# Looser lags in an attention loop, and PSUM operands and a new order of work in a selective-scan loop

**Profiler page.** The page is one execution under the profiler, slowest core; times in us unless marked ns, Lnnn a source line. Parts: engine busy times, 40 slices in busy tenths (PEclk is TensorE's granted clock), DMA queues, the critical chain, the costliest instruction groups (busy, mean ns, idle before and its releaser), DMA issues. The chain is left out here.

```text
span 24972.6 us, 307792 instructions
## 1 busy us (share of the span) xinstructions
PE 21144.1 (85%) x65258; PEld 7273.4 (29%) x65258; DVE 21917.4 (88%) x14636; ACT 16895.6 (68%) x33153; POOL 21083.8 (84%) x11431
## 2 busy tenths in 40 slices
PE   7777777788888888888888888888888888888888
PEld 3333333222222222222222222222222222222223
DVE  5555555799999999999999999999999999999994
ACT  3433333577777777777777777777777777777776
POOL 3333333699999999999999999999999999999994
PEclk8988888888888888888888888888888888888888
DMA  0000000477777777777777777777777777777774
GB/s 26 22 16 18 18 18 18 101 154 153 155 153 153 153 153 155 154 154 153 154 153 154 154 154 154 154 153 153 154 154 153 155 154 154 153 153 154 154 154 132
DMA packets 2053029, 3205.43 MB, mean 128 GB/s; under 512 B 318984, under 2 KB 2044104, under 8 KB 2044240
## 3 DMA queue, kind: packets, MB, share of 16 engines
q1 hardware_dynamic: 2050896, 3182.72, 58.7%
HBM read 1402.39 MB, written 131.24 MB: 61 GB/s over the span
## 5 line engine op out<-in xcount | busy, mean ns | idle before, releaser
L1329 DVE TENSOR_TENSOR_SCAN hb<-ex,hb 128x898 f32<-128x898 f32 x7168 | 14183.3, 2012 | 422.4 <-ACT ex L1087 415.6
L1281 POOL TENSOR_TENSOR prod<-hb,wb 128x896 f32<-128x896 f32 x7168 | 13880.3, 1955 | 727.2 <-DVE hb L1329 341.0
L1087 ACT ACTIVATE ex<-wb,A 128x448 f32<-128x448 f32 x14340 | 8544.9, 629 | 3877.7 <-DVE hb L1329 3817.0
L1294 POOL TENSOR_TENSOR hb<-wb 128x896 f32<-128x896 f32 x2688 | 5608.5, 2086 | 0.0
L910 PE MATMUL y_ps<-prod,sum_n 128*32 128x448 f32 x28704 | 3678.4, 589 | 1589.5 <-POOL prod L1281 1575.8
L1339 DVE TENSOR_TENSOR hb<-wb,d_ps 128x1792 f32<-128x1792 f32 (+1 forms) x2689 | 4525.9, 1683 | 32.1 <-PE d_ps L895 30.5
L895 PE MATMUL d_ps<-bcs,sel_b 32*128 32x448 f32 x5378 | 3058.2, 651 | 684.1 <-DVE hb L1339 664.9
L611 POOL TENSOR_TENSOR acc<-acc,ring 128x448 f32<-128x448 f32 (+1 forms) x1288 | 1512.6, 1174 | 1806.4 <-ACT ring L553 1786.4
L650 DVE TENSOR_TENSOR tmax<-tmax,ring 128x448 f32<-128x448 f32 x1288 | 1329.9, 1033 | 1354.2 <-ACT ring L549 1324.8
L553 ACT ACTIVATE ring<-ring 128x448 f32<-128x448 f32 x1400 | 791.6, 575 | 1937.7 <-DVE ring L660 1937.7
L910 PEld LDWEIGHTS y_ps<-prod,sum_n 128*32 128x32 f32 x28704 | 590.6, 110 | 4466.8 <-POOL prod L1281 2893.8
(11 more groups left out here) (173 smaller groups left out, 23387.9 us busy)
## 6 DMA issues: line engine op xcount, KB each, us to landing
wb<-st SPq DMA_DIRECT2D x14368, 112.0 KB, 2.3
wb<-scratch_bc SPq DMA_DIRECT2D x3588, 336.0 KB, 5.8
scratch_bc<-bcs SPq DMA_DIRECT2D x898, 56.0 KB, 6.6
xc_pad<-scratch_xn SPq DMA_DIRECT2D x34, 841.0 KB, 10.3
xc_pad<-scratch_xn SPq DMA_DIRECT2D x34, 840.8 KB, 14.4
xg<-in_x SPq DMA_DIRECT2D x9, 3136.0 KB, 10.2
scratch_xn<-xnp SPq DMA_DIRECT2D x58, 464.0 KB, 3.3
xs<-scratch_xn SPq DMA_DIRECT2D x231, 116.0 KB, 2.6
```

Of the source, the lines that this page charges most:

```text
L1087: ins = act.activation(ex[:, s % 2, 512 * i + 63 * (1 - i):512 * i + 63 * (1 - i) + CH], wb[:, T.par(off), DL + g, :], ACT.Exp, scale=A[:, ...
L1281: pool.tensor_tensor(prod[:, s % 4, :, :], state(k)[:, g:g + 2, :], wb[:, T.par(), CN + k:CN + k + 1, :].to_broadcast([P, 2, CH]), ALU.mult)\
L1294: pool.tensor_tensor(state(k)[:, g:g + 2, :], wb[:, T.par(), DU + g:DU + g + 2, :], wb[:, T.par(), b:b + 1, :].to_broadcast([P, 2, CH]), A ...
L1329: dve.tensor_tensor_scan(o, a, o, 0.0, ALU.mult, ALU.add).then_inc(h_s, 1)
```

**Starting point.**

| what | value |
|---|---|
| device time, median of 3 | 24977.26 us |
| profiled execution | 24974.58 us |
| its span in the trace | 24972.6 us |
| granted TensorE clock, mean | 0.878 |
| PE busy | 21144.1 us, 85% |
| DVE busy | 21917.4 us, 88% |
| ACT busy | 16895.6 us, 68% |
| POOL busy | 21083.8 us, 84% |
| first convolution copy of the second layer starts at | 4560.9 us |

**Task.**

```
scores = einsum('bdn,bdm->bnm', theta, phi) * DI ** -0.5
p = softmax(scores, axis=-1)
t = einsum('bdm,bnm->bdn', g, p)                 # then a 1x1 conv, a scale and + x

x = silu(conv3x3(x @ in_W) + conv_b)             # layer 2, per branch
xs = stack([x0, x1, reverse(x0), reverse(x1)])   # row order, column order, and both reversed
dts, B, C = split(xs . x_proj_W)                 # R = 4, N = 16, N = 16
delta = softplus(dts . dt_W + dt_b)
h = h * exp(delta * A) + (delta * u) * B         # over 3136 positions, 16 states of 128 channels
y = sum_n(h * C) + xs * Ds                       # the four directions are summed
y = layernorm(y) @ out_W
```

**Patch.** In attention the three lags become 30, 32 and 34 steps and the ring gets two more slots. ScalarE copies a tile before it takes the exponential of an older one. VectorE takes each maximum one step later, straight from the PSUM buffer and not from the ring, the first tile of a chunk too; the PSUM buffer is free once both the copy and the maximum are done.

In the second layer the convolution stays in PSUM (M) and ScalarE no longer copies it to SBUF with its bias; VectorE adds the bias and multiplies by the sigmoid in one operation that reads M, after scan 2. The norm's factor is written into M by ScalarE, and VectorE reads it from there. TensorE makes delta's sums ahead of the product for B and C, and the product for z behind the B spread and the first y sum. ScalarE's list is reordered with it.

```diff
-SUB_LAG, EX_LAG, AV_LAG = 29, 30, 32
-RING = 38
+SUB_LAG, EX_LAG, AV_LAG = 30, 32, 34
+RING = 40
 # TensorE, attention
                     pe.wait_ge(cp_s, done(TILES, b, i - 3))
+                    pe.wait_ge(mx_s, done(TILES, b, i - 3))
...
-                        if m == 3 and 0 < c <= NC:
+                        if m == 4 and 0 < c <= NC:
                             maxima_spread(b, c - 1)
 # ScalarE, attention
+                        if i < TILES:
+                            keep(b, i)
                         if 0 <= i - EX_LAG < TILES:
                             exponential(b, i - EX_LAG)
-                        if i < TILES:
-                            keep(b, i)
 # VectorE, attention
-                        dve.tensor_tensor(tmax[:, c % 2, :], slot(i - 1), slot(i), ALU.max).then_inc(mx_s, 1)
+                        dve.tensor_copy(tmax[:, c % 2, :], pp[:, i % 3, 0:CH]).then_inc(mx_s, 1)
...
-                        dve.tensor_tensor(tmax[:, c % 2, :], tmax[:, c % 2, :], slot(i), ALU.max).then_inc(mx_s, 1)
+                        dve.tensor_tensor(tmax[:, c % 2, :], tmax[:, c % 2, :], pp[:, i % 3, 0:CH], ALU.max)\
+                           .then_inc(mx_s, 1)
...
-                        if i < TILES:
-                            largest(b, i)
-                        if m == 2 and 0 < c <= NC:
+                        if 0 < i <= TILES:
+                            largest(b, i - 1)
+                        if m == 3 and 0 < c <= NC:
                             maxima(b * NC + c - 1)
 # TensorE, second layer: a buffer M is free after x_s and l_yn, not after cv_e and l_ln
                     spread_b(T, 0, 2)
+                    prep_delta(T, 2)
                     m_read(T)
                     prep_bc(T, 2)
-                    prep_delta(T, 2)
+                    spread_b(T, 1, 0)
+                    sum_states(T, 0, 0)
                     pe.wait_ge(bc_f, done(1, T.t(2)))
                     x_made(T)
                     prep_z(T, 3)
-                    spread_b(T, 1, 0)
-                    sum_states(T, 0, 0)
 # ScalarE, second layer
-                    act.activation(xN[:, at], M, ACT.Identity, bias=col("conv_b")).then_inc(cv_u, 1)
                     act.activation(sg[:], M, ACT.Exp, bias=neg_conv_b[:], scale=-1.0).then_inc(cv_e, 1)
...
-                    act.activation(yrs[:], yrs[:], ACT.Exp, scale=-0.5).then_inc(l_rs, 1)
+                    act.activation(M, yrs[:], ACT.Exp, scale=-0.5).then_inc(l_rs, 1)
...
                     prep_ln(T, 2)
+                    if T.was(2):
+                        sigmoid(v0 + NC + T.c_was)
                     decay(T, 0, 3)
                     carry(T, 0)
-                    prep_bc(T, 2)
-                    if T.was(2):
-                        sigmoid(v0 + NC + T.c_was)
...
                     decay(T, 0, 4)
+                    prep_delta(T, 2)
                     add_y(T, -1)
-                    prep_delta(T, 2)
+                    prep_bc(T, 2)
                     decay(T, 0, 5)
                     carry(T, 1)
+                    decay(T, 0, 6)
                     prep_z(T, 3)
-                    decay(T, 0, 6)
 # VectorE, second layer
-                    dve.tensor_tensor(xN[:, at], xN[:, at], sg[:], ALU.mult).then_inc(x_s, 1)
+                    dve.scalar_tensor_tensor(xN[:, at], M, col("conv_b"), sg[:], ALU.add, ALU.mult).then_inc(x_s, 1)
...
-                    dve.tensor_tensor(yc[:, at], yc[:, at], yrs[:], ALU.mult).then_inc(l_yn, 1)
+                    dve.tensor_tensor(yc[:, at], yc[:, at], M, ALU.mult).then_inc(l_yn, 1)
...
                     scan(T, 2)
+                    if T.was(2):
+                        silu(v_was + NC, T.c_was)
                     scan_input(T, 0, 2)
                     scan(T, 3)
                     scan(T, 4)
                     prep_du(T, 2)
-                    if T.was(2):
-                        silu(v_was + NC, T.c_was)
```

More of the change, by code:

```diff
@@ L177, in build @@
             cp_s = rated("cp_s", TILES)
-            mx_s = rated("mx_s", (NM - 1) * NC)
+            mx_s = rated("mx_s", TILES)
             mt_mm = rated("mt_mm", 2)
@@ L233, in build @@
             cv_mm = rated("cv_mm", 1)
-            cv_u = rated("cv_u", 1)
             cv_e = rated("cv_e", 1)
@@ L451, in maxima_turned @@
                     g = b * NC + c
-                    pe.wait_ge(mx_s, done((NM - 1) * NC, b, added(c, NM - 1)))
+                    pe.wait_ge(mx_s, done(TILES, b, c * NM + NM - 1))
                     pe.wait_ge(ln_s, done_two(g - 2))
@@ L518, in _ @@
                             pe.wait_ge(a_load, 16 * b + 32)
-                            pe.wait_ge(cp_s, done(TILES, b, TILES - 1))
+                            pe.wait_ge(mx_s, done(TILES, b, TILES - 1))
                         if 0 <= i - TILES < 2 * NC:
@@ L640, in largest @@
                     c, m = divmod(i, NM)
-                    n = (NM - 1) * NC
+                    dve.wait_ge(cp_s, done(TILES, b, i))
                     if m == 0:
-                        return
-                    dve.wait_ge(cp_s, done(TILES, b, i))
-                    if m == 1:
                         dve.wait_ge(mt_mm, done_two(b * NC + c - 2))
-                        dve.tensor_tensor(tmax[:, c % 2, :], slot(i - 1), slot(i), ALU.max).then_inc(mx_s, 1)
+                        dve.tensor_copy(tmax[:, c % 2, :], pp[:, i % 3, 0:CH]).then_inc(mx_s, 1)
                     else:
-                        dve.wait_ge(mx_s, done(n, b, added(c, m - 1)))
-                        dve.tensor_tensor(tmax[:, c % 2, :], tmax[:, c % 2, :], slot(i), ALU.max).then_inc(mx_s, 1)
+                        dve.wait_ge(mx_s, done(TILES, b, i - 1))
+                        dve.tensor_tensor(tmax[:, c % 2, :], tmax[:, c % 2, :], pp[:, i % 3, 0:CH], ALU.max)\
+                           .then_inc(mx_s, 1)
                 def maxima(g):
@@ L951, in conv @@
                             m_free(T)
-                            pe.wait_ge(cv_e, done(1, v - 1))
+                            pe.wait_ge(x_s, done(1, v - 1))
                         dy, dx = j % 3, 0 if j < 3 else 2
@@ L966, in tail_var @@
                     m_free(T)
-                    pe.wait_ge(l_ln, done(1, v - 1))
+                    pe.wait_ge(l_yn, done(1, v - 1))
                     pe.wait_ge(l_sq, done(1, v))
@@ L986, in m_read @@
                     if T.i == 1:
-                        pe.wait_ge(l_ln, done(1, v + c - 1))
+                        pe.wait_ge(l_yn, done(1, v + c - 1))
                         pe.wait_ge(l_yc, done(1, v + (NC - 1)))
                     if T.i == 2:
-                        pe.wait_ge(cv_e, done(1, v + NC + c - 1))
-                        pe.wait_ge(l_ln, done(1, v + (NC - 1)))
+                        pe.wait_ge(x_s, done(1, v + NC + c - 1))
+                        pe.wait_ge(l_yn, done(1, v + (NC - 1)))
                     if T.i == 3:
                         pe.wait_ge(l_bo, done(1, v + c - 1))
-                        pe.wait_ge(cv_e, done(1, v + NC + (NC - 1)))
+                        pe.wait_ge(x_s, done(1, v + NC + (NC - 1)))
                 def x_made(T):
@@ L1038, in _ @@
                     conv(c, c, range(6))
-                pe.wait_ge(cv_e, done(1, NC - 1))
                 pe.wait_ge(x_s, done(1, NC - 1))
@@ L1071, in _ @@
                     tail_var(c + UNITS * NC)
-                pe.wait_ge(l_ln, done(1, UNITS * NC + (NC - 1)))
+                pe.wait_ge(l_yn, done(1, UNITS * NC + (NC - 1)))
                 for c in range(NC):
@@ L1143, in conv @@
                 def conv(v, c):
-                    at = bass.ds(c * CH, CH)
                     act.wait_ge(cv_mm, done(1, v))
                     act.wait_ge(x_s, done(1, v - 1))
-                    passing(act, "act")
-                    act.activation(xN[:, at], M, ACT.Identity, bias=col("conv_b")).then_inc(cv_u, 1)
                     act.activation(sg[:], M, ACT.Exp, bias=neg_conv_b[:], scale=-1.0).then_inc(cv_e, 1)
```

**Outcome.** New time over old: 0.9582, so faster.

The changed kernel takes 23926.97 us (median of 4 runs, 23924.76 to 23930.81) against 24969.92 us for the kernel before on the same chip: a ratio of 0.9582, 95% interval 0.9565 to 0.9599, or 1043 us less. The profiled execution took 23924.76 us, its span is 23922.9 us and its mean granted clock 0.907.

A forecast was written before the change was run, and what follows sets the result against it. Attention was taken as bound by a loop of latencies, then TensorE; the second layer by nearly full VectorE and GpSimd. 24977 - 810 (attention) - 350 (second layer) = 23820 us, range 23500 to 24200.

The forecast's parts named there:

- 810 us saved in attention: Attention: some 145 steps of each of 8 images, each 0.7 us shorter, save 810 us.
- 350 us saved in the second layer: Second layer: GpSimd lets perhaps half to two thirds of VectorE's 620 us through, taken as 350 us.
- the ring of waits: Attention: copy about 0.5 us, maximum 1.10, subtraction 0.61, exponential 0.58, then the next copy; 3.0 us a tile.
- The size of the new step: Attention: TensorE binds at 2.0 us a tile plus each chunk's small products, taken as 2.3 us a step.
- Silu and the norm: Second layer, VectorE: silu from 1.63 to 0.61 us, norm from 0.97 to 0.61, 310 us over 224 turns each.
- 620 us: Second layer: the amount of which GpSimd was to let perhaps half to two thirds through.
- the new order would take away part of the decay waits: Second layer: the order removes part of VectorE's 344.5 us idle for late decays; no separate size given.
- GpSimd's floor: Second layer: GpSimd idles only 499.2 of 16000 us, so no turn falls much below 21.5 us.
- strongest way to a slower time: Second layer: M held, B and C later; late DMA costs 1.5 us a turn, 1340 us, about 25500; slower 0.04.

**Why the prediction was right in total and wrong in both its terms.**

The forecast was 23820 us, made of 810 us saved in attention and 350 us saved in the second layer. The kernel takes 23927 us, made of 1418 us saved before the first scan and 369 us lost after it. The total came out by luck: the two misses, 608 and 719 us, nearly cancel. The main cause of the gain is that the ring of waits in attention was opened; the second layer took 369 us back. The largest cause of that is that ScalarE's copy of the last y sum was put behind its copy of delta, which waits for a DMA; with this move undone the kernel takes 489 us less.

**The bound of attention was named rightly.** The forecast said that a ring of waits (copy, maximum, subtraction, exponential, next copy) set the 3.0 us a tile, and not an engine. The measured step went from 3.01 to 1.82 us. With the old lags and order put back and the maximum still from PSUM it was 2.59 us, and the kernel took 24840 us; with the new lags and the maximum back in SBUF it was 1.92 us, and the kernel took 24040 us. So opening the ring is the main cause of the measured gain. Without the PSUM operand it moves the second layer's first scan from 4640 to 3339 us, 1301 us; the PSUM operand is worth 498 us with the ring closed and 117 us with it open. The gains of each one alone overlap and must not be added.

**The size of the new step was wrong.** The forecast named TensorE as the next limit, took 2.0 us a tile for it from busy time, noted that overlap was in it, and added the small products to reach 2.3 us, a gain of 0.7 us on 145 steps of each of the 8 images. TensorE is the limit, but the step is 1.82 us. The same 99 tiles (75 to 174) of the fourth image, before and after (span, busy time of PE, PEld, DVE, ACT and POOL, granted clock, DMA share, GB/s):

```profile
1348.40:1646.50 298.10, 213.65 (x507) 100.73 (x506) 181.25 (x221) 120.35 (x231) 120.96 (x103) 0.88 0.04 13
```

```profile
1308.90:1489.40 180.50, 179.60 (x519) 91.96 (x518) 138.91 (x228) 117.36 (x231) 118.60 (x104) 1.00 0.07 22
```

For nearly the same matmuls TensorE was busy 2.16 us a tile before and 1.81 us after. Two things are in the difference, and no run separates them. The granted clock was 0.88 before and is 1.00 now. And a pair of matmuls is recorded as 0.92 us long, though in a dense stretch the next pair starts 0.75 us after it. The starts tell the floor. Weight loads of the kernel before, in a dense stretch:

```profile
1516.22 0.19 PEld L447 LDWEIGHTS pp<-th,ph 128*128 128x128 f32 x1 [0.19 <-issue]
...
1516.60 0.19 PEld L447 LDWEIGHTS pp<-th,ph 128*128 128x128 f32 x1 [0.19 <-issue]
...
1516.98 0.19 PEld L473 LDWEIGHTS pp<-ring,gT 128*128 128x128 f32 x1 [0.19 <-issue]
...
1517.35 0.19 PEld L473 LDWEIGHTS pp<-ring,gT 128*128 128x128 f32 x1 [0.19 <-issue]
```

They are 0.38 us apart, four to a tile: 1.5 us. The chunk's small products add about 0.3 us (their share of the starts in these tiles of the changed kernel), and that is the 1.82 us measured. The step fell by 1.32 us over 45 tiles of an image (30 to 75) and by 1.19 us over the 99 behind them; for 8 images that is 1417 us, the whole gain in attention.

**Silu and the norm became as short as forecast, and for silu it is shown to pay.** Both were put at 0.61 us; they measured 0.66 and 0.60. With silu's operand alone back in SBUF, and with it ScalarE's copy of the convolution, silu took 1.48 us and the kernel 24188 us, 261 us more. No run put the norm back alone. The forecast let 350 of 620 us through. It gives no working for the 620; GpSimd's idle time of 499.2 us in 721 turns comes to that in 896. The idle time ahead of GpSimd's products did not shrink: it rose from 499 to 937 us in 16000, most of it for TensorE's y sums.

**The step that failed is that the new order would take away part of the decay waits.** VectorE's idle time for late decays rose from 338 to 490 us in 16000. Turns of directions 1 and 2 became 0.63 and 0.62 us shorter, 21.5 and 21.7 us, near the 21.5 us that the forecast had set as GpSimd's floor. Those of directions 3 and 4 rose by 0.98 and 1.90 us. Over 224 turns of each that sums to some 366 us, the measured loss. The largest cause is one move on ScalarE: the copy of the last y sum was put behind the copy of delta. Delta's copy waits for the DMA that still reads the last delta from the same buffer. Before the change its waits ended with TensorE's sums and hardly ever with the DMA. Delta's copy from 6000 to 22000 us, before and then after:

```profile
L1135 ACT COPY st<-s_ps 128x448 f32<-128x448 f32 x721 | 394.3, 547 | 773.6 <-PE s_ps L929 759.6 <-DMA wb<-st 13.4
```

```profile
L1132 ACT COPY st<-s_ps 128x448 f32<-128x448 f32 x708 | 374.5, 529 | 668.9 <-DMA wb<-st 470.1 <-PE s_ps L927 194.7
```

ScalarE in a turn of direction 4 of the changed kernel, then TensorE:

```profile
12023.77 0.53 ACT L1132 COPY st<-s_ps 128x448 f32<-128x448 f32 x1 [2.49 <-DMA wb<-st]
12024.20 1.00 ACT L1181 COPY ya<-y_ps 128x448 f32<-128x448 f32 x1
...
12029.89 0.63 ACT L1103 ACTIVATE da<-m_ps,cols 128x448 f32<-128x448 f32 x1 [2.04 <-PE m_ps L930]
```

```profile
12025.30 1.86 PE L906 MATMUL y_ps<-ya,ident 128*128 128x448 f32 x2 [3.21 <-issue]
12027.09 1.72 PE L908 MATMUL y_ps<-prod,sum_n 128*32 128x448 f32 x8
12028.75 1.10 PE L930 MATMUL m_ps<-xN,w_dt 128*128 128x448 f32 x2
```

The DMA holds delta's copy 2.49 us, the y copy follows, TensorE's first y sum needs it and starts after 3.21 us of waiting, z is now behind that sum, ScalarE waits 2.04 us for z, and the decays behind it come late. TensorE's wait is put down to "issue", which hides what it was. With the y copy alone put back ahead of delta's copy the kernel took 23438 us, 489 us less, and direction 4 fell from 23.92 to 22.26 us a turn. With that one move undone what follows the first scan takes 20202 us, 130 us less than before the change.

**Holding M until VectorE has read it has a price, and most of it does not show in the changed kernel.** With the second layer's order of before on TensorE and ScalarE, and the tile M held, TensorE waited 21.1 us in seven turns of direction 3 for silu, that direction took 25.8 us a turn, and the kernel 24661 us; what follows the first scan took 1099 us more than before the change. The forecast had named such a case as its strongest way to a slower time, with 1.5 us in every turn and 1340 us in all. In the changed kernel TensorE waits about 0.7 us a turn of direction 3 for silu.

What stays open is the rest of direction 3: with the y copy put back it still takes 23.0 us a turn against 22.3 before the change. Two waits of TensorE stand in it that the kernel before did not have, 0.7 us a turn for silu and 1.5 us for ScalarE's reading of z ahead of the convolution. The second, ahead of the products that stand there in place of the convolution, is there in the other directions too (1.6 to 1.8 us a turn), with turns of 21.4, 21.5 and 22.3 us, so it does not explain direction 3 by itself; there TensorE also has the convolution and is busy 140 of 161 us. Moving z ahead in the changed kernel only exchanged that wait for one for the copy of B and C (23.6 us a turn). Taking silu's wait away by a copy to SBUF made silu slower (24.5 us a turn). No run took either wait away with nothing in its place.

**What to carry to other kernels.**

Where every engine of a pipeline idles a quarter of the time or more, follow the waits round: if they close in a ring, a step or two of slack in the order can be worth more than a faster instruction (1301 us against 498 here), and the next bound is read from start-to-start times and not from busy time. In an engine's fixed list, ask of every instruction that is moved forward what it can wait for, a transfer above all, and who waits for what now stands behind it. Split a repeating stage by kind of turn before pricing a change, since a mean over all turns hid two gains and two losses here.

**What the runs showed of the hardware.**

In attention TensorE's granted clock rose where its waits were taken away. In the 99 tiles whose rows stand above TensorE was busy 72% of the time at a granted clock of 0.88 before, and 99% at 1.00 after. In a whole image of attention, with the steps at its start and end, it was busy 73% of 560 us at 0.89 before, and 94% of 380 us at 0.97 after. The trace has only full and half speed (2.4 and 1.2 GHz), so these are shares of the two. Taking waits away thus went with cheaper matmuls too: 584 ns on the mean for the score matmuls before, 541 ns after. The Trainium skill, in "TensorE: Matmul & The Clock Gate", Part 1, says that the throttled state is the default and activity releases it; these stretches agree. In the second layer the busy share does not tell the clock: in direction 1 of one unit TensorE was busy 86% of 156 us at a granted clock of 0.81 before the change, and 81% of 149 us at 0.92 after it.

VectorE's cost of two SBUF inputs depends on GpSimd's work beside it. Three instructions of attention before the change: a maximum with GpSimd idle, an addition of GpSimd, and the maximum that starts during it:

```profile
1515.27 0.63 DVE L650 TENSOR_TENSOR tmax<-tmax,ring 128x448 f32<-128x448 f32 x1 [1.65 <-ACT ring L549]
...
1517.27 1.13 POOL L608 TENSOR_TENSOR acc<-ring 128x448 f32<-128x448 f32 x1 [7.36 <-ACT ring L553]
...
1517.58 1.31 DVE L650 TENSOR_TENSOR tmax<-tmax,ring 128x448 f32<-128x448 f32 x1 [1.15 <-ACT ring L549]
```

Of the 1288 maxima with two SBUF inputs before the change, the 406 with no GpSimd instruction beside them took 0.61 to 0.63 us, and the 882 others 0.85 to 1.51 us. Where the maximum of a chunk's first two tiles, also from SBUF, started just before GpSimd's addition (40 of 56 times), it kept its 0.63 us, and the addition took 1.60 us in place of 1.13. With one input in PSUM, after the change, the maximum took 0.61 to 0.62 us with GpSimd at work or not, and silu 0.66 us in place of 1.63, at the same 448 columns. The Trainium skill, in "SBUF — State Buffer", section "Who interferes with whom", says that a VectorE instruction with two SBUF inputs contends with a GpSimd instruction that reads SBUF, and one with at most one SBUF input outside the 2-port modes does not. The trace agrees on both.
